# Two-layer graph network: layer 1's picks and scatters run inside layer 0's cell loop, with two steps or more per block

### What does this kernel compute?

```python
def layer0(h, src, dst, edge_type, ...):          # h: 12500 x 128
    msg = h[src] @ W_msg.T + b_msg + edge_embed[edge_type]
    messages = segment_sum(msg, dst, 12500)       # 212500 edges, sorted by dst
    return gru_cell(messages, h)                  # two sigmoids, one tanh

def layer1(x, src, dst, ...):
    agg = segment_sum(x[dst], src, 12500)         # the other way round
    h = ((1 + eps) * x + agg) @ W1.T + b1
    h = relu(batch_norm(h))                       # over all nodes
    return h @ W2.T + b2

h = relu(layernorm(x)); x = x + layer0(h, src, dst, edge_type_9)
h = relu(layernorm(x)); x = x + layer1(h, src, dst)
```

### What was edited?

- Steps: each block gets two extra steps instead of one (`E // P + 2 * BLOCKS`), so that the step groups go from 440 to 464, in both layers; the 1664 gathers and 1664 scatters stay. Step groups are numbered so that the four tiles of one group always lie within two neighbouring tile groups.
- The cell, the layer norm and the first 56 step groups of picks are one unrolled loop of 66 turns: one cell turn (49 of them) and one step group of picks in each. The deviation and its reciprocal are made for four turns at a time; a turn's norm follows its cell by 6 or 8 turns, the pick by as many. New x goes to eight buffers and not back into H, and only the normed rows are written there. ScalarE does every norm; VectorE takes the cell's last addition from GpSimd.
- Picks use two PSUM banks, not four, and a pick waits for the banks cleared after the group before. ScalarE moves rows once per step group (464 times), with places from a table made on the way; a group that completes no tile group goes to a spare place.
- A scatter waits for the DMAs of the scatter group two before, and then tells ScalarE that a slot is free.
- The reads of the sorted table beside the picks, and of the step targets, are issued by ScalarE and not by SyncE.

Longer runs of removed lines, and blank lines, are left out of the diff.

```diff
@@ -22,7 +22,7 @@
 EPAD = COLS * P
 TILES = EPAD // P
 TPP = TILES // P
-STEPS = E // P + BLOCKS
+STEPS = E // P + 2 * BLOCKS
 CH = 16
 PAIRS = -(-STEPS // (2 * CH))
 CHUNKS = 2 * PAIRS
@@ -63,6 +63,15 @@
 NG = 2
 GW = NG * P
 TURNS = BLOCKS // NG
+XB1, XSEMS = 8, 4
+LN_ENDS = (1, 3) + tuple(range(7, TURNS - 1, 4)) + (TURNS - 1,)
+STREAMED = -(-TURNS // (2 * GPC)) 
+SLOT_LAG = 2
+AHEAD = TURNS // RGROUPS * RGROUPS
+OWN_AT = 2 * STREAMED
+CELL_AT = TILES
+TRASH = 2 * CH * RW + 2 * CH * RW + 2 * G * P
+STEPW = max(3 * SW, TRASH - 2 * CH * RW + G * RW)
...
@@ -93,10 +102,10 @@
 def pick_phases():
-    turns = TURNS // 2
-    plan, at = [(0, 1, None, 0, 0), (1, turns, None, 0, 0), (turns, turns + 1, None, 0, 0)], turns + 1
+    turns = STREAMED + TURNS // 2
+    plan, at = [(STREAMED, turns, None, 0, 0), (turns, turns + 1, None, 0, 0)], turns + 1
     for z in range(NPASS - 1):
-        a = -(-(-(-(TILES_BY[z] + BLOCKS) // CH)) // 2)
+        a = -(-(-(-(TILES_BY[z] + 2 * BLOCKS) // CH)) // 2)
...
             def x1_out(i):
                 x1v = x1_d.rearrange("(b p) f -> p b f", p=P)
                 sp.wait_ge(S("x1_kept"), i + 1)
-                sp.dma_start(x1v[:, ds(i * NG, NG), :], H[:, ds(i * GW, GW)].rearrange("p (b f) -> p b f", f=F)) \
-                    .then_inc(S("x1_out"), 16)
+                sp.dma_start(x1v[:, i * NG:(i + 1) * NG, :], x1buf[i % XB1].rearrange("p (b f) -> p b f", f=F)) \
+                    .then_inc(S(f"x1_out{i % XSEMS}"), 16)
...
+            for i in range(TURNS):
+                x1_out(i)
+                if i + 2 < TURNS:
+                    cell_in(i + 2, i % 2)
+                if i % GPC == 2 and i >= 10:
+                    c = (i - 10) // GPC
+                    sp.wait_ge(S("pick_oh"), (c + 1) * GPC)
+                    loc_in(sp, c + 2, c % 2)
+            def relay_rows(m, r):
+                last = sp.value_load(endrow[:, ds(m, 1)], min_val=1, max_val=GROUPS + 1)
+                sp.wait_ge(S("row_slot"), last)
+                nc.sync.sem_inc(S("row_moved"), 1)
+            with sp.Fori(AHEAD // RGROUPS, TGROUPS // RGROUPS) as j:
                 for r in range(RGROUPS):
-                    sp.wait_ge(S(f"ring_dma{r}"), GATHERED + TILES_BY[z] // (RGROUPS * G) * G * 16)
-
...
             def scatter(m):
-                pool.wait_ge(S("row_moved"), m + 1)
+                if m >= SLOT_LAG:
+                    f = m - SLOT_LAG
+                    pool.wait_ge(S(f"ring_dma{f % RGROUPS}"), GATHERED + (f // RGROUPS + 1) * (G * 16))
+                    nc.gpsimd.sem_inc(S("ring_free"), G)
+                if m < AHEAD:
+                    pool.wait_ge(S("row_slot"), pool.value_load(endrow[:, m:m + 1], min_val=1, max_val=GROUPS))
+                    plain(pool)
+                else:
+                    pool.wait_ge(S("row_moved"), m - AHEAD + 1)
                 for q in range(G):
                     pool.indirect_dma_start(
                         out=rows_d[:, :], out_offset=bass.IndirectOffsetOnAxis(ap=posE[:, m * G + q:m * G + q + 1], axis=0),
@@ -684,6 +697,8 @@
             pool.wait_ge(S("pads_out"), 16 * sum(SCHUNKS[z] - USED[z] // CH for z in range(NPASS)) + NPASS * BLOCKS * 32)
             pool.wait_ge(S("posE_ready"), 1)
+            pool.wait_ge(S("steprow_in"), 64)
+            nc.gpsimd.sem_inc(S("ring_free"), (RGROUPS - 1) * G + 1)
...
-            def gates(i, k):
+            def gates(i):
+                k = i % 2
                 act.wait_ge(S("gates_ps"), i + 1)
                 nc.scalar.activation(rbuf[k], bank(2 * k)[:, 0:GW], ACT.Sigmoid, bias=brz[:, 0:1])
                 wait(act, "zhn_ready", i - 1)
                 nc.scalar.activation(zbuf[k], bank(2 * k)[:, GW:2 * GW], ACT.Sigmoid, bias=brz[:, 1:2]).then_inc(S("gates_rz"), 1)
-            def candidate(i, k):
+            def candidate(i):
+                k = i % 2
                 act.wait_ge(S("cand_in"), i + 1)
                 wait(act, "hn_ready", i - 1)
                 nc.scalar.activation(nbuf[k], tbuf[k], ACT.Tanh, bias=bcol[:, 2:3]).then_inc(S("cand"), 1)
+            def move_msg(i):
+                act.wait_ge(S("msg_T"), i + 1)
+                nc.scalar.copy(Y[:, i * GW:(i + 1) * GW], bank(4)[:, 0:GW]).then_inc(S("msg_moved"), 1)
+            def deviation1(e):
+                a, b = (v * NG for v in ln_turns(e))
+                act.wait_ge(S("x1_stats"), e + 1)
+                nc.scalar.activation(sdn[:, a:b], mvn[:, 2 * a:2 * b].rearrange("p (b t) -> p b t", t=2)[:, :, 1], ACT.Sqrt,
+                                     bias=const("lneps")).then_inc(S("sdn_ready"), 1)
+            def norm1(i):
+                act.wait_ge(S("ln_ready"), sum(i > e for e in LN_ENDS) + 1)
+                for b in range(NG):
+                    n = i * NG + b
+                    o = nc.scalar.activation(H[:, n * P:(n + 1) * P], x1buf[i % XB1][:, b * P:(b + 1) * P], ACT.Relu,
+                                             bias=nbn[:, n:n + 1], scale=rstdn[:, n:n + 1])
+                o.then_inc(S("h2_norm"), 1)
+            place_regs = [act.alloc_register(f"slot_place{q}") for q in range(2 * GPC)]
+            picks_f = ps[:, 6:8, :].rearrange("p a b -> p (a b)")
+            def slot_regs(c):
+                nc.scalar.load(place_regs, slot_places[:, ds(c * (2 * GPC), 2 * GPC)])
+            def move_rows(n, g):
+                src = act.snap(place_regs[g], min_val=0, max_val=512)
+                dst = act.snap(place_regs[GPC + g], min_val=0, max_val=TRASH)
+                key = act.value_load(slot_keys[:, ds(n, 1)], min_val=1, max_val=TILES - G + 1)
+                rows = ring_steps[:, ds(dst, G * RW)].rearrange("p (q w) -> p q w", w=RW)
+                act.wait_ge(S("ring_free"), key)
+                plain(act)
+                nc.scalar.copy(rows[:, :, KEY:KEY + 1], key_cols[:, ds(key, G)].unsqueeze(2))
+                act.wait_ge(S("picked"), n + 1)
+                plain(act)
+                nc.scalar.copy(rows[:, :, 0:F], picks_f[:, ds(src, 512)].rearrange("p (q f) -> p q f", f=F)) \
+                    .then_inc(S("row_slot"), 1)
+                act.wait_ge(S("row_slot"), n + 1)
+                plain(act)
+                nc.scalar.copy(picks_f[:, ds(src, 512)], zeros_b[:, :]).then_inc(S("bank_clear"), 1)
             act.wait_ge(S("agg_added"), GROUPS)
             act.wait_ge(S("brz_set"), 1)
-            def move_msg(i, k):
-                act.wait_ge(S("msg_T"), i + 1)
-                nc.scalar.copy(Y[:, ds(i * GW, GW)], bank(6 + k)[:, 0:GW]).then_inc(S("msg_moved"), 1)
-
+            act.wait_ge(S("ring_tails"), 1)
             for k in range(2):
...
+                move_msg(k)
+            for g in range(2):
+                nc.scalar.copy(bank(6 + g), zeros_b[:, :]).then_inc(S("bank_clear"), 1)
+            streamed = 2 * GPC * STREAMED
+            for i in range(streamed + 10):
+                for n in (n for n in range(streamed) if n + norm_lag(n) + 2 == i):
+                    if n == 0:
+                        act.wait_ge(S("gathers_landed"), 1)
+                        act.wait_ge(S("slots_in"), 32)
+                    if n % GPC == 0:
+                        slot_regs(n // GPC)
+                    move_rows(n, n % GPC)
+                    if n % GPC == GPC - 1 and n // GPC + 2 > (TURNS - 11) // GPC + 2:
+                        loc_in(act, n // GPC + 2, n // GPC % 2)
+                if i < TURNS:
+                    gates(i)
+                if i + 2 < TURNS:
+                    move_msg(i + 2)
+                if 1 <= i <= TURNS:
+                    candidate(i - 1)
+                if i - 4 in LN_ENDS:
+                    deviation1(i - 4)
+                for t in (t for t in range(TURNS) if t + norm_lag(t) == i):
+                    norm1(t)
+            act.wait_ge(S("x1_kept"), TURNS)
+            def srows_in(s, k):
+                act.dma_start(srows[k].rearrange("p a w -> p (a w)"), rows_v[ds(s, 1), :, :].rearrange("a p w -> (a p) w")) \
+                    .then_inc(S(f"rows_in{k}"), 16)
+            def slots_and_feed(j, k, sums, first, own):
+                c = j * 2 + k
+                if first in FIRST_C:
+                    z = FIRST_C.index(first)
+                    landed(act, z)
+                    for s, h in ((first, first % 2), (first + 1, 1 - first % 2)):
+                        wait(act, "sum_done", (s - 1) * GPC)
+                        srows_in(s, h)
+                slot_regs(c)
+                for g in range(GPC):
+                    move_rows(c * GPC + g, g)
+                    if g == GPC - 1 and not (isinstance(c, int) and c + 2 >= CHUNKS):
+                        loc_in(act, c + 2, k)
+                    for i, (s, h) in enumerate(sums):
+                        if (i * GPC + GPC - 1) // len(sums) == g:
+                            after = [FIRST_C[z + 1] for z in range(NPASS - 1) if isinstance(s, int) and s < FIRST_C[z + 1]]
```

(160 more changed lines are left out.)

327 lines of the change are left out of this document (113 added, 214 removed).

### What did one profiled run look like?

The page is one execution under the profiler, slowest core; times in us unless marked ns, Lnnn a source line. Parts: engine busy times, 40 slices in busy tenths (PEclk is TensorE's granted clock), DMA queues, the critical chain, the costliest instruction groups (busy, mean ns, idle before and its releaser), DMA issues.

```text
span 4804.5 us, 80211 instructions
## 1 busy us (share of the span) xinstructions
PE 3114.2 (65%) x17495; PEld 2576.0 (54%) x17496; DVE 2704.7 (56%) x4814; ACT 1585.4 (33%) x3268; POOL 3359.1 (70%) x3510
## 2 busy tenths in 40 slices
PE   4576777777777777777944444444446777777767
PEld 3455555555555555555743433333336776777756
DVE  7787777777777777765741111111114665666657
ACT  4433333333333333333442222222222222222246
POOL 1577777777777777775247777777777777777763
PEclk9665555655555555556965555555558888889989
DMA  5333333333333222221222222222224555555565
GB/s 154 98 82 80 81 81 80 80 80 81 81 81 80 69 53 53 52 53 46 79 87 82 82 86 82 82 82 86 81 81 168 191 190 189 190 200 202 198 211 166
DMA packets 316351, 514.08 MB, mean 107 GB/s; under 512 B 73398, under 2 KB 231785, under 8 KB 300237
## 3 DMA queue, kind: packets, MB, share of 16 engines
q1 hardware_dynamic: 209293, 286.59, 18.4%
q0 software_dynamic: 106944, 226.05, 16.1%
HBM read 331.72 MB, written 180.64 MB: 107 GB/s over the span
## 4 chain that ended last, share of the span: by engine, by line
POOL 61%; issue 25%; PE 7%; DVE 3%; DMA 2%; ACT 1%; DVEq 0%; SPq 0%; ACTq 0%; POOLq 0%
POOL sb_ring L658 31%; POOL rows_by_src L681 30%; PE ps L1757 2%; PE ps L1733 1%; DMA rows_by_src<-sb_ring,sb_posE 1%; DVE sb_Y L1377 1%; PE ps L1718 1%; DMA sb_stepE<-rows_by_src 1%; PE ps L1587 1%; PE ps L1777 0%; PE ps L1769 0%; POOL sb_oh L670 0%; PE ps L1730 0%; DVE sb_stepE L952 0%; ACT sb_ring L717 0%
## 5 line engine op out<-in xcount | busy, mean ns | idle before, releaser
L681 POOL DMA_INDIRECT rows_by_src<-sb_ring,sb_posE x1664 | 1645.5, 989 | 555.7 <-issue 500.4
L658 POOL DMA_INDIRECT sb_ring<-msg_table,sb_stepE x1664 | 1585.6, 953 | 602.8 <-issue 506.0
L1718 PE MATMUL ps<-sb_H,sb_oh 128*128 x3520 | 744.9, 380 | 838.8 <-ACT ps L853 681.2
L1718 PEld LDWEIGHTS ps<-sb_H,sb_oh 128*128 128x128 f32 x3520 | 648.8, 277 | 931.8 <-issue 931.6
L1587 PE MATMUL ps<-sb_ring,sb_oh 128*128 x3520 | 875.1, 422 | 378.6 <-SPq L477 305.3
L1587 PEld LDWEIGHTS ps<-sb_ring,sb_oh 128*128 128x128 f32 x3520 | 746.4, 307 | 469.0 <-issue 455.8
L1359 DVE TENSOR_SCALAR sb_oh<-sb_oh,sb_cf 128x512 f32<-128x512 bf16 x440 | 219.8, 501 | 1020.5 <-PE ps L1718 1020.5
L777 ACT CAST sb_counts<-ps 54x512 bf16<-54x512 f32 x440 | 254.8, 579 | 1301.8 <-PE ps L1601 1296.9
L859 ACT CAST sb_ring<-sb_skeyE 128x4 f32 (+1 forms) x416 | 82.1, 197 | 1424.9 <-DMA rows_by_src<-sb_ring,sb_posE 1416.0
L1216 DVE TENSOR_TENSOR sb_Y<-sb_Y,ps 128x512 f32 x440 | 301.2, 685 | 329.2 <-PE ps L1609 323.8
L1601 PE MATMUL ps<-sb_oh,sb_toh 128*54 128x128 bf16 x1760 | 308.3, 294 | 215.4 <-issue 200.5
(11 more groups left out here) (235 smaller groups left out, 4022.0 us busy)
## 6 DMA issues: line engine op xcount, KB each, us to landing
sb_stepE<-rows_by_src SPq DMA_DIRECT2D x114, 1088.0 KB
sb_oh<-step_targets SPq DMA_DIRECT2D x110, 512.0 KB
rows_by_src<-sb_cf SPq DMA_DIRECT2D x588, 68.0 KB
sb_ring<-msg_table,sb_stepE POOLq DMA_INDIRECT x1664
rows_by_src<-sb_ring,sb_posE POOLq DMA_INDIRECT x1664
sb_ring<-rows_by_src SPq DMA_DIRECT2D x11, 1088.0 KB, 5.3
msg_table<-sb_oh SPq DMA_DIRECT2D x14, 448.0 KB, 3.2
sb_oh<-in_x SPq DMA_DIRECT2D x49, 128.0 KB, 2.1
```

The costliest lines, as they stand in the source:

```text
L658: pool.indirect_dma_start(out=ring[:, m % RGROUPS * G + q, 0:F], out_offset=None, in_=table_d[:, :], in_offset=bass.IndirectOffsetOnAxis(a ...
L681: pool.indirect_dma_start(out=rows_d[:, :], out_offset=bass.IndirectOffsetOnAxis(ap=posE[:, m * G + q:m * G + q + 1], axis=0), in_=ring[:, ...
L1718: m = mm(picked_ps[:, ds(slot, P)], pick[g][:, q * P:(q + 1) * P], H[:, ds(off, P)], start=False, stop=True, skip_group_check=True)
```

### How long did it take before?

| | |
|---|---|
| median of 3 runs | 4806.39 us |
| the profiled execution, time and span | 4806.39 us, 4804.5 us |
| busy: TensorE, VectorE, ScalarE, GpSimd | 3114.2, 2704.7, 1585.4, 3359.1 us |
| TensorE's mean granted clock | 0.657 |
| chain that ended last, by engine | GpSimd 61%, issue 25%, TensorE 7%, VectorE 3%, DMA 2% |

### What happened to the run time?

Run time went down by 1.4%.

The changed kernel takes 4738.2 us (median of 6 runs, 4734.14 to 4747.06) where the kernel before takes 4804.98 us beside it: a ratio of 0.9862, 95% interval 0.9849 to 0.9875, 67 us or 1.4% gained. The forecast was 104 us.

A forecast was written before the change was run, and what follows sets the result against it. GpSimd was taken to bound both layers. The earlier first scatter less the loop's 20 to 25 us left 135 to 140 us; 137 less 33 given back made about 104 us gained: 4703 us, range 4668 to 4755 us.

The forecast's parts named there:

- the earlier first scatter: Between layer 0's last gather and the first scatter: most of GpSimd's 211 us gap goes, 161 us gained.
- the loop of cell and picks: Unrolled loop: the next four turns' late norm and 56 turns at 0.2 to 0.4 us over pace cost 20 to 25 us.
- 33 us elsewhere: Given back outside the loop: longer scatters, second wait, picks and reads beside the sums, a few us of added step groups.
- The first scatter: After the last gather: some 50 us, from 18 us end of layer 0 and nine turns at 3.6 us.
- The 24 added step groups of layer 0: Layer 0: the added step groups stay hidden under the gathers but for a few us.
- The pace of the loop: Unrolled loop: a cell turn with a pick takes 4.6 to 5 us, about the pace GpSimd needs.
- The fear of one pick group in flight: Late sums above all: pick, move, clear chain exceeds 4.6 us; 0.3 us more per group gives 4840 us; slower had 0.05.
- longer scatters: GpSimd's scatters: busier VectorE lengthens some of them, costing 5 to 10 us.
- the second wait: Each scatter group: its second wait costs up to 10 us.
- the late sums: TensorE 76% busy stretch: two-bank waits, ScalarE-issued reads and 5% more picks per tile cost 10 to 15 us.

### Why the kernel gained 67 us and not the 104 us forecast

**The main cause of the gain** is the one forecast: GpSimd, which sets the pace of both layers, issued no gather and no scatter for 211 us between the last gather and the first scatter, and now for only 44 us. With all the streamed picks held back until the cell was through, and everything else of the change kept, the kernel took 4844.65 us: 106 us more than the changed kernel's 4738.2, and 40 us more than the kernel before it. So the overlap is more than the whole gain, and the rest of the change (two extra steps per block, two banks, other waits) is paid for out of it. Which part of the rest costs how much was not taken apart.

**The sum, term by term.** The forecast had 161 us from the earlier first scatter, less 20 to 25 us in the loop of cell and picks, less 33 us elsewhere: 104. Measured were 176 us (167 from the shorter gap, 9 from an earlier last gather), less 54 us in the loop, less 55 us elsewhere: 67. The forecast's range held, but partly by luck: 15 us more than forecast at the first scatter made up for some of the 50 us too little reckoned behind it.

**The first scatter: right, a little better.** It was forecast 50 us after the last gather, and came after 44 us. The 24 added step groups of layer 0 did stay under the gathers: TensorE's waits for gathered tiles fell from 305 to 239 us. That the last gather started 9 us earlier was not forecast; a wait of 9.1 us among the gathers of the kernel before is gone, and no run says why.

**The pace of the loop: the step that missed.** The forecast took 4.6 to 5 us for a turn with a pick, from busy times at full clock, and so 20 to 25 us of loss against GpSimd's 4.6 us per step group. Measured: 23.8 us for four turns, 5.95 us each, and 54 us in which GpSimd waited for ScalarE's moves. The pick's own work was well sized (its eight matmuls took 1.06 to 1.15 us, for which 1.1 was forecast), but the sum had left out two things, each once per four turns:

- *Two table loads of ScalarE.* The square root of the batch and the sigmoid after it each load a table of functions, 1.28 us (1283 ns, 13 of each). One of the 26 loads is there without the square root too; the other 25 are 32 us on an engine whose moves GpSimd waits for. With a function that needs no other table in the square root's place the kernel took 4710.94 us, 27 us less (30 us by the gains against the kernel before, timed beside each). The Trainium skill ("ScalarE: Activation LUTs", What ACT_TABLE_LOAD costs) gives about 1283 ns for the load, as the trace has it, and a drain of about 1380 ns beside it; the trace shows no such gap here, as the square root starts 0.02 us after its load and the load 0.01 us after the tanh ends.
- *Register loads of TensorE, and the clock behind them.* Once per four picks TensorE reads 32 offsets into registers. It stands for 2.4 to 2.7 us, and its next eight matmuls take 2.07 us where the others take 1.06 to 1.15: the granted clock goes to its lower level (1.2 GHz) in the gap and stays there for some 7 us. Mean clock in the loop: 0.84, and 1.00 in the cell of the kernel before. With the square root replaced, these loads taken out and the pick's wait for the norm loosened, turns took 4.18 us at clock 1.00, GpSimd's waits on ScalarE after the first scatter were 12 us, where they were 28 with the square root alone replaced, and the kernel took 4689.93 us, 21 us less again (17 by the gains against the kernel before). The Trainium skill ("TensorE: Matmul & The Clock Gate", Part 1) has 1.2 GHz as the clock of an idle array and 2.4 GHz as that of a busy one; here the trace agrees in the direction, with 0.50 behind the gap and 1.00 in the stretch without such gaps.

A wait of TensorE for the batch's norm, which the profile names ahead of some of these picks, is the rival of the register loads. With that wait loosened alone the kernel took 4739.56 us, and TensorE still stood for 2.5 us with all that it waits for long done; with the square root alone replaced, the norm had ended 0.50 us ahead of the pick. So the loads are the likely cause, though the run without them had loosened this wait too, and no row of the profile shows the loads themselves.

Without both the kernel gains 114 us (4804.15 - 4689.93), a little over the 104 forecast: these two are more than the whole shortfall. The turn of 4.18 us says also that the 4.6 to 5 us were too high for what the forecast did count.

**The fear of one pick group in flight: not borne out in the loop.** The strongest way to a slower kernel was that pick, move and clear become a chain of over 4.6 us per step group. Free of the two stops, the loop ran at 4.18 us per group with the cell's work beside it, and with the picks held back behind the cell they came every 3.82 us even at half clock.

**What is given back elsewhere: too low.** For longer scatters 5 to 10 us were forecast, 15.5 measured (998 ns, 989 before). The reason given, a busier VectorE, doesn't cover them: in the calm stretch from 2560 to 3500 us VectorE is busy 14% of the time (12% before), and yet some 10 of the 15.5 us arise there, with 0.974 us per scatter where it was 0.961. For the second wait up to 10 us were forecast, and the waits on DMAs exceed the usual pause by 10 us; with a wait on the scatter group three before, not two, the kernel was 7 to 10 us faster. For the late sums 10 to 15 us were forecast: 38 us of waits against 19 before, so 19. Another 11 us are waits that the profile puts down to nothing.

**Left open.** Why a scatter takes longer in the calm stretch too: every kernel here with the change fits 732 to 735 scatters into those 940 us where the kernel before fits 743, and no run says why. And what the last sums lack was not found: with their reads issued by SyncE again the kernel took 4746.28 us, no gain, and the two banks for four and the 5% more picks per tile were not tested by themselves.

### What carries over to other kernels?

When two stages are laid over each other, count per turn not only the busy times but what neither stage did per turn before: switches of ScalarE's table when functions of two sets now alternate, and register loads of an engine that had slack in its old place and has none in the new. Here a stop of TensorE once in four turns cost its own 2.4 to 2.7 us and then some 7 us at half clock. And to know what an overlap is worth, shift it away with all else kept: here that told a gain of 106 us from a cost of 40.

### What did the runs show of the hardware that I had not expected?

- Where TensorE loads 32 registers between the cell and a pick, it starts no matmul for 2.4 to 2.7 us, and the profile names that time "issue", or by a semaphore that happened to rise in it.
- A scatter's DMA wait of 0.30 us is mostly the pause between any two scatters under another name: 230 waits, 80.3 us, of which moving the wait a group further took back 7 to 10 us.
- 32 us of added table loads lay on an engine that was busy only 67% of the stretch, and still 27 us showed in the end time.
